# The pattern layer's exact selection as loops instead of unrolled code, with its flags in another PSUM bank and other threshold steps

## The chip, the cores and the metric

The program runs on one core of one Trainium2 chip. The metric is the time of one execution on the device in microseconds. Before the change it is 3680.44 us, the median of 3 runs (3679.26 to 3684.14).

## The reference, cut to what matters

A small vision tower: patch embedding, an attention layer, a layer of eight experts, a memory layer and last the pattern layer, which the change touches. The layers ahead of it end some 2567 us into the span. The pattern layer works on 64 x 144 = 9216 rows (tokens) of 128 numbers. For each row it computes

```
input_acts   = gelu(x @ input_patterns.T)               # 512 numbers; only the 64 largest are kept
process_acts = gelu(kept @ process_input_weights.T)     # 256 numbers; the 128 largest are kept
p_weights    = softmax(the 128 kept)                    # times their rows of process_values: 64 numbers
output_acts  = gelu(agg_value @ output_input_weights.T) # 512 numbers; only the 64 largest are kept
h           += kept @ output_patterns
```

So each row has three selections, of 64 in 512, 128 in 256 and 64 in 512. They are called IN, PROC and OUT here.

## The kernel before, in words

The 9216 rows are 24 chunks of three tiles of 128 rows, one row to a partition. The layer is one function, `patterns`, with a program for each engine, written out in windows: in window j VectorE (DVE) selects PROC of chunk j, IN of chunk j+2 and OUT of chunk j-2, while TensorE (PE), ScalarE (ACT) and GpSimd (POOL) compute the activations and thresholds that later windows select by. There are 28 windows in which DVE works, j = -2 to 25. Windows -3 to 4 are written out, windows 5 to 20 are a loop on each engine (`windows`, L1658) with two windows to a pass and eight passes, and the rest are written out again.

A selection isn't done exactly at first. A threshold is guessed from the row's sum (`TopK`, L1557 on). IN and OUT then correct it twice: ACT counts how many numbers lie above it (`sign`, L1934), POOL moves it by the count's distance from a goal times a step (`refine_once`, `refine_twice`). The goal and the two damping factors of the steps are the numbers in `SEL_IN` and `SEL_OUT`. DVE takes what is above the threshold and climbs down from there through the largest below it until it has 64 (`climb`). It can climb between 0 and 15 numbers, and no quarter of a row may give eight of them; a row outside of that is marked in the tile `far` (L2098). PROC has one correction and four rounds of eight (`select_proc`).

PE sums the marks of the nine tiles over the partitions into nine flags in PSUM (L1886, `FLAGS_AT`), in bank 6 beside the layer's result `FINAL_AT`. Before that matmul PE waits for `far` and for ACT's copy of `FINAL_AT` to `pat_final` (L2009). DVE copies the flags (L2180), adds them up (L2181), takes the largest of each next PROC row (L2189, `best`), loads the sum into a register (L2191) and branches on it (L2192). If it is zero DVE jumps over all of `redone`. If not, it loads the nine flags one by one (L2128) and for each that is set does that tile's selection again, exactly: `full`, k/8 rounds of the eight largest (L2123) and their removal (L2124), 8 rounds for IN and OUT and 16 for PROC. This code is unrolled over tiles and rounds. Behind it a MEMSET (L2202) closes the window; PE's transposes of the next window (L1845) and through them ACT (`pat_probT`, L1963) wait for it. ACT's first work in a window (`pat_neg_best`, L1955) waits for `best`.

Of the kernel before, what the change touches and what calls it, by code (L numbers as in the profile page):

```python
# [16 lines left out]
U32 = mybir.dt.uint32  # L17
ALU = mybir.AluOpType
# [13 lines left out]
NIN, NPROC, NOUT, DPV = 512, 256, 512, 64  # L32
K_IN, K_PROC, K_OUT = 64, 128, 64
# [4 lines left out]
CHUNK = 3 * P  # L38
# [1538 lines left out]

TAKEN = -1.6e38
SEL_IN = TopK(NIN, K_IN, 57, (1.0, 0.7))  # L1580

SEL_PROC = TopK(NPROC, K_PROC, 117, (0.8,), rounds=4, floor=1e-30)
SEL_OUT = TopK(NOUT, K_OUT, 57, (1.0, 0.7))

def patterns(core):
# [4 lines left out]
    nc, hT, dram, bank = core.nc, core.hT, core.dram, core.bank  # L1591
    NT = CHUNK // P
# [7 lines left out]
    PROC_AT = [bank[5][:, 0:NPROC], bank[7][:, 0:NPROC], bank[5][:, 0:NPROC]]  # L1600
    BACK_AT = [bank[5], bank[2], bank[5]]
    FINAL_AT = bank[6][:, 0:CHUNK]
    FLAGS_AT = bank[6][0:1, CHUNK:CHUNK + 3 * NT]
    PROC, IN, OUT = 0, NT, 2 * NT
    with ExitStack() as mem:
        sb = core.tiles("pat", mem)
# [6 lines left out]
        act_in, act_proc, act_out = two("act_in", P, NT * NIN), two("act_proc", P, NT * NPROC), two("act_out", P, NT * NOUT)  # L1613
# [19 lines left out]
        redo = sb("redo", 1, 3 * NT + 1)  # L1633
        carrier, best = sb("carrier", P, 4), sb("best", P, NT)
        top, masked = three_("top", P, 8), three_("masked", P, 8)

        below = three_("below", P, NIN)
        left_proc = three_("left_proc", P, NPROC)
        kept_in, kept_out = sb("kept_in", P, NT * NIN), sb("kept_out", P, NT * NOUT)
        keptT, outT = three_("keptT", P, NIN), three_("outT", P, NOUT)  # L1640
        expo = two("expo", P, NT * NPROC)
        neg_best, prob = sb("neg_best", P, NT), sb("prob", P, NT * NPROC)
        probT, aggT = sb("probT", P, NT * NPROC), sb("aggT", DPV, NT * P)
        psums, rsum = sb("prob_sums", P, NT), sb("rsum", P, NT)
        final = two("final", P, CHUNK)
# [6 lines left out]
        s = {n: core.sem("pat_" + n) for n in names.split()}  # L1652
# [11 lines left out]
        def real(c):  # L1664

            return not isinstance(c, int) or 0 <= c < NCHUNK
# [9 lines left out]
        of = lambda tile, t, width: tile[:, t * width:(t + 1) * width]  # L1676

        with nc.Block() as block:
# [97 lines left out]
            def _(pe):  # L1776
# [3 lines left out]
                def window(j, par):  # L1780
                    odd = 1 - par
                    o, p, i, z = j - 1, j + 1, j + 3, j - 3
# [56 lines left out]
                    if real(o):  # L1839
                        at_least(pe, s["act_out"], NT * o)  # L1840
                        at_least(pe, s["outT"], NT * (z - 1) + 2)
                        for t in range(NT):
                            for c in range(NPROC // P):
                                n = t * NPROC + c * P
# [5 lines left out]
                    if real(o):  # L1850
                        pe.wait_ge(s["probT"], o + 1)
                        for t in range(NT):
                            for c in range(NPROC // P):
                                n = t * NPROC + c * P
# [26 lines left out]
                        finish(2).then_inc(s["fin"], 1)  # L1881
                    if picks(j):
                        pe.wait_ge(s["far"], closed(j))
                        if real(z):
                            pe.wait_ge(s["final"], z + 1)
                        mm(FLAGS_AT, core.ones[:, 0:1], far[:, :], start=True, stop=True).then_inc(s["flags"], 1)  # L1886

                windows(pe, window)
# [125 lines left out]
            def _(dve):  # L2014
                v, tt = nc.vector, nc.vector.tensor_tensor
                chain, again = LocalChain(dve, s["chain"]), LocalChain(dve, s["again"])
# [92 lines left out]
                def weigh(t, par):  # L2109
                    cut = slice(t * NPROC, (t + 1) * NPROC)  # L2110
                    return v.scalar_tensor_tensor(
                        out=prob[:, cut], in0=left_proc[t][:, :], scalar=TAKEN / 2, in1=expo[par][:, cut],
                        op0=ALU.is_lt, op1=ALU.mult, accum_out=psums[:, t:t + 1])

                def invert(t):
                    return v.reciprocal(rsum[:, t:t + 1], psums[:, t:t + 1])

                def full(sel, mark, src):

                    again.begin()  # L2120
                    for r in range(sel.k // 8):
                        from_ = mark if r else src
                        again.link(v.max(top[0][:, :], from_))  # L2123
                        again.link(v.match_replace(mark, top[0][:, :], from_, TAKEN))  # L2124

                def redone(n, body):

                    dve.reg_load(flag, redo[0:1, n:n + 1].bitcast(U32))  # L2128
                    with dve.If_ne(flag, 0):
                        body()  # L2130

                def full_kept(sel, t, tiles, kept):
                    full(sel, below[t][:, :], of(tiles, t, NIN))
                    again.link(v.scalar_tensor_tensor(out=of(kept, t, NIN), in0=below[t][:, :], scalar=TAKEN / 2,
                                                      in1=of(tiles, t, NIN), op0=ALU.is_lt, op1=ALU.mult))

                def full_weights(t, par):
                    full(SEL_PROC, left_proc[t][:, :], of(act_proc[par], t, NPROC))
                    again.link(weigh(t, par))
                    again.link(invert(t))  # L2140

                def window(j, par):
                    odd = 1 - par
                    if not picks(j):
                        return
                    a, b, c = real(j), real(j + 2), real(j - 2)
                    v.memset(carrier[:, 0:1], 0.0)
                    chain.begin()
                    settled = []
                    for part_, there in ((PROC, a), (IN, b), (OUT, c)):  # L2150
                        if not there:
                            settled.append(chain.mark(v.memset(far[:, part_:part_ + NT], 0.0)))
                    if a:
                        settled.append(select_proc(j, par))
                    if b:
                        dve.wait_ge(s["thr_in"], j + 3)
                        dve.wait_ge(s["signs_in"], 3 * NT * (j + 3))
                        settled.append(climb(SEL_IN, act_in[par], ladder_in[par], signs_in[par], cand_in, left_in, stage_in,
                                             checks_in, star_in, togo_in, IN))
                    if c:  # L2160
                        dve.wait_ge(s["thr_out"], j - 1)
                        dve.wait_ge(s["signs_out"], 3 * NT * (j - 1))
                        settled.append(climb(SEL_OUT, act_out[par], ladder_out[par], signs_out[par], cand_out, left_out,
                                             stage_out, checks_out, star_out, togo_out, OUT))
                    chain.after(max(settled))
                    v.memset(carrier[:, 1:2], 0.0).then_inc(s["far"], 1)

                    if b:
                        at_least(dve, s["tr_in"], NT * (j + 2))
                        held = keep(act_in[par], kept_in, star_in)  # L2170
                    if c:
                        at_least(dve, s["tr_out"], NT * (j - 2))
                        held = keep(act_out[par], kept_out, star_out)
                    if a:
                        dve.wait_ge(s["expo"], NT * (j + 1))
                        at_least(dve, s["tr_prob"], j)
                        at_least(dve, s["act_out"], NT * j)
                        summed = [chain.mark(weigh(t, par)) for t in range(NT)]
                    dve.wait_ge(s["flags"], closed(j))
                    v.tensor_copy(redo[:, 0:3 * NT], FLAGS_AT)  # L2180
                    loadable = chain.mark(v.tensor_reduce(redo[:, 3 * NT:3 * NT + 1], FLAGS_AT, AX.X, ALU.add))  # L2181
                    if a:
                        chain.after(summed[-1])
                        for t in range(NT):
                            held = chain.mark(invert(t))
                    if real(j + 1):
                        dve.wait_ge(s["act_proc"], NT * (j + 2))
                        at_least(dve, s["neg_best"], j + 1)
                        v.tensor_reduce(best[:, :], heads(act_proc[odd][:, :], NT), AX.X, ALU.max).then_inc(s["best"], 1)  # L2189
                    chain.after(loadable)  # L2190
                    dve.reg_load(flag, redo[0:1, 3 * NT:3 * NT + 1].bitcast(U32))  # L2191
                    with dve.If_ne(flag, 0):  # L2192
                        chain.after(held)
                        for t in range(NT):
                            if a:
                                redone(PROC + t, lambda: full_weights(t, par))
                            if b:
                                redone(IN + t, lambda: full_kept(SEL_IN, t, act_in[par], kept_in))
                            if c:
                                redone(OUT + t, lambda: full_kept(SEL_OUT, t, act_out[par], kept_out))  # L2200
                    chain.after(held)
                    v.memset(carrier[:, 2:3], 0.0).then_inc(s["window"], 1)  # L2202

# [66 lines left out]
```

## Time and profile before

| | |
|---|---|
| median of the runs shown | 3680.44 us |
| the profiled execution's own time | 3676.21 us |
| its span in the trace | 3674.1 us |
| busy in the span: PE, DVE, ACT, POOL | 78%, 65%, 50%, 18% |
| DVE windows of the pattern layer | 28, from 2566.7 to 3663.2 us |
| tiles selected again in them | 2 of PROC, 3 of IN, 3 of OUT |

The shares are over the whole span. In the last 1100 us DVE is busy 8 or 9 tenths, PE 5 or 6. An idle time is put down in the profile to what ended it; "issue" there means that the engine waited for nothing that the profile shows.

### The profile page before, as it was taken

Reading aid. Unit: us, or ns where it says so; the run is one execution under the profiler, and the core shown is the slowest. Engines: PE = TensorE matmul, PEld = TensorE weight load, DVE = VectorE, ACT = ScalarE, POOL = GpSimd, SP = SyncE. Lnnn points to the kernel's source line nnn. Section 1 sums busy time; section 2 is a strip of 40 time slices with the busy share of each in tenths; the row PEclk is TensorE's granted clock in tenths of the full one; section 3 lists DMA queues with packets and bytes.
Section 4 is the critical chain, followed back from the end, with each engine's and each line's share of the span. In section 5 each row is a group of like instructions: output and inputs, shape, how many; then the busy total and the mean of one; then the engine's idle time right before and its main releaser. Section 6 shows DMA issues by size and latency. Waiting matters only on the chain. (4 is left out here: it accounts for less than half of the span.)

```text
span 3674.1 us, 53973 instructions
## 1 busy us (share of the span) xinstructions
PE 2857.7 (78%) x15668; PEld 2404.6 (65%) x15668; DVE 2370.5 (65%) x7498; ACT 1840.0 (50%) x3923; POOL 660.1 (18%) x912
## 2 busy tenths in 40 slices
PE   8799999999999979999999986885555455656545
PEld 6588888888888868888888874553334344534444
DVE  4366666666666445655556556371778888888886
ACT  1355555555555433443434335513686566767653
POOL 0043343433434300000000000500111111111100
PEclk9799999999999989999999989995767777777776
DMA  8322222222222200000000000000000000000000
GB/s 304 98 67 72 64 64 73 59 74 63 65 72 59 50 35 1 0 0 0 0 0 0 0 6 0 0 0 14 1 4 6 5 5 5 5 5 5 5 5 12
DMA packets 99421, 119.88 MB, mean 33 GB/s; under 512 B 18409, under 2 KB 93425, under 8 KB 98866
## 3 DMA queue, kind: packets, MB, share of 16 engines
q1 hardware_dynamic: 98818, 117.36, 11.5%
q14 instruction: 139, 1.14, 0.1%
q10 hardware_dynamic: 432, 0.85, 0.1%
q8 instruction: 32, 0.52, 0.1%
HBM read 37.93 MB, written 4.72 MB: 12 GB/s over the span
## 5 line engine op out<-in xcount | busy, mean ns | idle before, releaser
L997 ACT ACTIVATE moe_gel<-banks,moe_up_b 128x384 f32<-128x384 f32 x384 | 220.9, 582 | 375.3 <-PE banks L924 375.0
L1053 DVE SCALAR_TENSOR_TENSOR moe_hid<-banks,moe_up_b,moe_gel 128x384 f32<-128x384 f32 x384 | 235.0, 617 | 260.0 <-ACT moe_gel L997 260.0
L547 PE MATMUL banks<-att_u_hi,att_m_lo 128*128 128x288 f32 x1024 | 320.0, 312 | 0.0
L922 PE MATMUL banks<-moe_x_hi,moe_w_lo 128*128 128x384 f32 x768 | 286.8, 373 | 41.1 <-DVE moe_hid L1053 38.2
L548 PE MATMUL banks<-att_u_hi,att_m_hi 128*128 128x288 f32 x1024 | 302.3, 295 | 0.0
L549 PE MATMUL banks<-att_u_lo,att_m_hi 128*128 128x288 f32 x1024 | 302.2, 295 | 0.0
L932 PE MATMUL banks<-moe_w_down,moe_hid 128*128 128x128 f32 x2304 | 290.2, 276 | 1.4
L932 PEld LDWEIGHTS banks<-moe_w_down,moe_hid 128*128 128x128 f32 x2304 | 282.4, 191 | 5.8 <-issue 5.4
L924 PE MATMUL banks<-moe_x_hi,moe_w_hi 128*128 128x384 f32 x768 | 261.9, 341 | 0.0
L923 PE MATMUL banks<-moe_x_lo,moe_w_hi 128*128 128x384 f32 x768 | 261.6, 341 | 0.0
L496 POOL TENSOR_TENSOR att_zs<-att_z 128x576 f32<-128x576 f32 x128 | 201.4, 1595 | 201.5 <-ACT att_z L705 132.4
L1845 PE MATMUL banks<-const,pat_prob 128*128 128x128 f32 x144 | 36.7, 428 | 233.2 <-DVE pat_carrier L2202 233.2
L1835 PE MATMUL banks<-pat_w_out,pat_outT 128*128 128x128 f32 x576 | 117.4, 369 | 122.5 <-ACT pat_outT L1950 122.2
L839 DVE TENSOR_TENSOR att_u_lo<-banks,att_u_hi 128x432 fp32r<-128x432 f32 (+1 forms) x192 | 106.0, 558 | 139.7 <-ACT att_u_hi L745 139.7
L547 PEld LDWEIGHTS banks<-att_u_hi,att_m_lo 128*128 128x128 f32 x1024 | 193.1, 189 | 4.3
L548 PEld LDWEIGHTS banks<-att_u_hi,att_m_hi 128*128 128x128 f32 x1024 | 193.3, 189 | 3.4
L549 PEld LDWEIGHTS banks<-att_u_lo,att_m_hi 128*128 128x128 f32 x1024 | 193.1, 189 | 0.0
L1835 PEld LDWEIGHTS banks<-pat_w_out,pat_outT 128*128 128x128 f32 x576 | 106.1, 275 | 130.6 <-ACT pat_outT L1950 130.4
L922 PEld LDWEIGHTS banks<-moe_x_hi,moe_w_lo 128*128 128x128 f32 x768 | 147.9, 193 | 58.5 <-DVE moe_hid L1053 49.9
L1845 PEld LDWEIGHTS banks<-const,pat_prob 128*128 128x128 f32 x144 | 27.4, 221 | 235.6 <-issue 173.6
L905 POOL TENSOR_TENSOR moe_x_lo<-moe_xn,moe_x_hi 128x384 fp32r<-128x384 f32 x24 | 25.0, 1042 | 801.3 <-ACT moe_x_hi L1030 801.3
L1067 DVE SCALAR_TENSOR_TENSOR moe_acc<-banks,moe_tokw,moe_acc 128x128 f32<-128x128 f32 x504 | 145.8, 345 | 34.2 <-PE banks L932 18.9
(355 smaller groups left out, 7928.3 us busy)
## 6 DMA issues: line engine op xcount, KB each, us to landing
x<-in_x SPq DMA_DIRECT2D x32, 858.0 KB, 4.6
att_kk<-att_k_hi SPq DMA_DIRECT2D x256, 72.0 KB, 2.1
att_kk<-att_k_lo SPq DMA_DIRECT2D x256, 72.0 KB, 2.1
att_qq<-att_q_hi SPq DMA_DIRECT2D x256, 72.0 KB, 2.1
att_qq<-att_q_lo SPq DMA_DIRECT2D x256, 72.0 KB, 2.1
out_tokens<-pat_final SPq DMA_DIRECT2D x24, 192.0 KB, 2.1
fold_w<-in_att_w SPq DMA_DIRECT2D x1, 2048.0 KB, 17.4
moe_w_up<-in_moe_up SPq DMA_DIRECT2D x1, 2048.0 KB
```

Source lines behind the costliest of these rows:

```text
L496: add = lambda out, a, b: nc.gpsimd.tensor_tensor(out, a, b, ALU.add)
L547: mm(out, w["m_lo"][:, m], u_hi[:, of_head(h)], start=h == 0, stop=False)
L548: mm(out, w["m_hi"][:, m], u_hi[:, of_head(h)], start=False, stop=False)
L549: last = mm(out, w["m_hi"][:, m], u_lo[:, of_head(h)], start=False, stop=False)
L922: mm(out, w_lo[:, cut], x_hi[par][:, :], start=True, stop=False)
L923: mm(out, w_hi[:, cut], x_lo[par][:, :], start=False, stop=False)
L924: last = mm(out, w_hi[:, cut], x_hi[par][:, :], start=False, stop=True)
L932: last = mm(bank[4 + e % 2][:, t * P:(t + 1) * P], hid[e % 2][:, c * CHUNK + t * P:c * CHUNK + (t + 1) * P], w_down[:, (2 * e + c) * D:(2 ...
L997: f(gel[c][:, :], bank[2 * c][:, 0:CHUNK], ACT.Gelu_apprx_sigmoid, bias=up_b[:, 4 * e + c:4 * e + c + 1]).then_inc(s["gelu"], 1)
L1053: v.scalar_tensor_tensor(out=hid[e % 2][:, c * CHUNK:(c + 1) * CHUNK], in0=bank[2 * c + 1][:, 0:CHUNK], scalar=up_b1[:, m:m + 1], in1=gel[ ...
L1067: last = v.scalar_tensor_tensor(out=acc[:, cut], in0=src, scalar=w, in1=acc[:, cut], op0=ALU.mult, op1=ALU.add)
L1835: mm(out, outT[t][:, m * P:(m + 1) * P], w_out[:, m * D:(m + 1) * D], start=m == 0, stop=False)
```

## The change

- `full` copies the tile first and then loops over the rounds, with a register count; before, the rounds were written out.
- `redone` loops over the three tiles of a kind, with the flag and the tiles addressed by a register, and there is one such loop for each kind; before, the nine cases were written out.
- The flags are in bank 3, which holds the second tile of the output activations. PE waits for ACT's reading of that (`act_out`) instead of for the copy of the result.
- The steps of IN are damped by 0.9 and 0.5 instead of 1.0 and 0.7, those of OUT by 0.9 and 0.6, and OUT's goal is 55 instead of 57.

```diff
-SEL_IN = TopK(NIN, K_IN, 57, (1.0, 0.7))
+SEL_IN = TopK(NIN, K_IN, 57, (0.9, 0.5))
-SEL_OUT = TopK(NOUT, K_OUT, 57, (1.0, 0.7))
+SEL_OUT = TopK(NOUT, K_OUT, 55, (0.9, 0.6))
...
-    FLAGS_AT = bank[6][0:1, CHUNK:CHUNK + 3 * NT]
+    FLAGS_AT = bank[3][0:1, 0:3 * NT]
...
                         pe.wait_ge(s["far"], closed(j))
-                        if real(z):
-                            pe.wait_ge(s["final"], z + 1)
+                        if real(o):
+                            pe.wait_ge(s["act_out"], NT * o + 2)
                         mm(FLAGS_AT, core.ones[:, 0:1], far[:, :], start=True, stop=True).then_inc(s["flags"], 1)
...
                     again.begin()
-                    for r in range(sel.k // 8):
-                        from_ = mark if r else src
-                        again.link(v.max(top[0][:, :], from_))
-                        again.link(v.match_replace(mark, top[0][:, :], from_, TAKEN))
-
-                def redone(n, body):
-
-                    dve.reg_load(flag, redo[0:1, n:n + 1].bitcast(U32))
-                    with dve.If_ne(flag, 0):
-                        body()
+                    again.link(v.tensor_copy(mark, src))
+                    with dve.Fori(0, sel.k // 8):
+                        again.begin()
+                        again.link(v.max(top[0][:, :], mark))
+                        again.link(v.match_replace(mark, top[0][:, :], mark, TAKEN))
+
+                def redone(base, body):
+
+                    with dve.Fori(0, NT) as t:
+                        dve.reg_load(flag, redo[0:1, bass.ds(t + base, 1)].bitcast(U32))
+                        with dve.If_ne(flag, 0):
+                            body(t)
...
                         chain.after(held)
-                        for t in range(NT):
-                            if a:
-                                redone(PROC + t, lambda: full_weights(t, par))
-                            if b:
-                                redone(IN + t, lambda: full_kept(SEL_IN, t, act_in[par], kept_in))
-                            if c:
-                                redone(OUT + t, lambda: full_kept(SEL_OUT, t, act_out[par], kept_out))
+                        if a:
+                            redone(PROC, lambda t: full_weights(t, par))
+                        if b:
+                            redone(IN, lambda t: full_kept(SEL_IN, t, act_in[par], kept_in))
+                        if c:
+                            redone(OUT, lambda t: full_kept(SEL_OUT, t, act_out[par], kept_out))
```

DVE at the end of a window with all three kinds, before: the branch and the start of the first tile's unrolled rounds (`pat_top` holds the eight largest, `pat_left_proc` the tile).

```order
L2191 TENSOR_LOAD pat_redo
L2192 COMPARE_AND_BRANCH
L2128 TENSOR_LOAD pat_redo
L2129 COMPARE_AND_BRANCH
L121 ISA
L2123 MAX pat_top<-pat_act_proc 128x8
L2124 MATCH_REPLACE pat_left_proc<-pat_top,pat_act_proc 128x256
L2123 MAX pat_top<-pat_left_proc 128x8
```

Behind the branch on the sum (now L2200) the loop over the three tiles begins; this is its body, as far as the branch that closes the loop over the rounds.

```order
L2130 TENSOR_LOAD pat_redo
L2131 COMPARE_AND_BRANCH
L121 ISA
L2121 ISA
L2121 COPY pat_below<-pat_act_proc 128x256
L2122 UNCONDITIONAL_BRANCH
L121 ISA
L2124 MAX pat_top<-pat_below 128x8
L2125 MATCH_REPLACE pat_below<-pat_top,pat_below 128x256
L2122 REGISTER_ALU
L2122 COMPARE_AND_BRANCH
```

Between the branch on the sum and the MEMSET that closes the window there stood 240 instructions in a window with all three kinds, 177 in one with two and 63 in one with a single kind; now there stand 57, 39 and 19. One pass of the window loop is 405 instructions of the listing long, where it was 771.

PE at the end of a window, as a difference: the register count of the wait for `act_out` stands in front of the flags' matmul.

```order
 L1836 MATMUL banks<-const,pat_hs 128x128
 L1883 REGISTER_ALU
+L1885 REGISTER_ALU
 L1886 MATMUL banks<-pat_far,const 1x9
 L91 REGISTER_ALU
```

Nothing else moved on PE, and the listings of ACT and SP are the same as before, POOL's too but for line numbers.

## Rows read from the trace of the kernel before

**Rows 1.** Waits of DVE in the pattern layer: us in total, times, longest.

```profile
DVE pat_carrier L2202 <- issue: 64.4, 23, 6.4
DVE pat_carrier L2147 <- issue: 24.5, 8, 3.8
...
DVE pat_redo L2180 <- PE banks L1886: 15.5, 9, 3.6
...
DVE pat_left_proc L2026 <- issue: 9.9, 8, 1.6
```

**Rows 2.** Waits of PE in the pattern layer, the same columns.

```profile
PE banks L1886 <- ACT pat_final L2009: 61.7, 21, 3.4
```

**Rows 3.** Stretches between L2202 MEMSETs: length, busy us of each engine, clock.

```profile
2702.02:2842.16 140.14, 74.48 (x330) 57.83 (x330) 111.64 (x556) 97.44 (x255) 25.25 (x72) 0.73 0.02 5
2842.16:2899.83 57.67, 23.92 (x110) 18.59 (x110) 48.78 (x229) 29.54 (x77) 8.13 (x20) 0.71 0.02 5
2899.83:3501.18 601.35, 340.44 (x1540) 266.57 (x1540) 516.31 (x2578) 403.59 (x1049) 97.03 (x279) 0.76 0.02 6
3083.91:3123.55 39.64, 24.34 (x110) 19.00 (x110) 33.34 (x177) 28.93 (x76) 6.21 (x20) 0.80 0.02 6
3123.55:3161.72 38.17, 25.07 (x110) 19.78 (x110) 33.57 (x177) 28.79 (x76) 8.19 (x20) 0.77 0.02 6
3501.18:3557.37 56.19, 21.48 (x104) 17.44 (x104) 48.33 (x229) 21.36 (x53) 3.21 (x12) 0.68 0.01 4
3557.37:3638.38 81.01, 58.00 (x240) 43.78 (x240) 57.48 (x314) 46.04 (x112) 6.95 (x28) 0.69 0.03 8
3638.38:3663.24 24.86, 6.71 (x44) 6.18 (x44) 21.55 (x81) 2.24 (x4) 0.00 (x0) 0.64 0.03 10
```

**Rows 4.** First rounds of exact selections: count, ns min/median/max, first and last start.

```profile
L2123 DVE MAX8 pat_top<-pat_act_out x3: 694/694/695, 2788.6 to 3650.1; 128x8 f32<-128x512 f32 x3
...
L2123 DVE MAX8 pat_top<-pat_act_in x3: 694/694/695, 3015.2 to 3237.0; 128x8 f32<-128x512 f32 x3
...
L2123 DVE MAX8 pat_top<-pat_act_proc x2: 428/428/428, 2877.5 to 3534.6; 128x8 f32<-128x256 f32 x2
```

**Rows 5.** DVE's timeline at the end of window 11: start, duration, [idle before].

```profile
3120.03 0.15 DVE L2180 COPY pat_redo<-banks 1x9 f32<-1x9 f32 x1
...
3120.38 0.92 DVE L2189 TENSOR_REDUCE pat_best<-pat_act_proc 128x3 f32<-128x768 f32 x1
3123.55 0.06 DVE L2202 MEMSET pat_carrier<- 128x1 f32 x1 [2.25 <-issue]
```

**Rows 6.** ACT's timeline in window 11, first and last work, and the next window's first.

```profile
3085.86 0.80 ACT L1963 COPY pat_probT<-banks 128x768 f32<-128x768 f32 x1 [1.27 <-PE banks L1845]
...
3117.14 0.47 ACT L2009 COPY pat_final<-banks 128x384 f32<-128x384 f32 x1
3121.33 0.20 ACT L1955 ACTIVATE pat_neg_best<-pat_best 128x3 f32<-128x3 f32 x1 [3.73 <-DVE pat_best L2189]
```

**Rows 7.** The branch at the end of window -2, from the line's view.

```profile
L2192 DVEq COMPARE_BRANCH  x1: 72/72/72, 2596.2 to 2596.2; - x1
```

**Rows 8.** DVE's timeline behind that branch.

```profile
2596.87 0.06 DVE L2202 MEMSET pat_carrier<- 128x1 f32 x1 [1.25 <-issue]
```

**Rows 9.** DVE's timeline of PROC's exact selection in window 6, and behind it.

```profile
2877.46 0.43 DVE L2123 MAX8 pat_top<-pat_act_proc 128x8 f32<-128x256 f32 x1 [0.27 <-issue]
...
2878.45 0.43 DVE L2123 MAX8 pat_top<-pat_left_proc 128x8 f32<-128x256 f32 x1
...
2899.83 0.06 DVE L2202 MEMSET pat_carrier<- 128x1 f32 x1 [6.00 <-issue]
2903.49 0.06 DVE L2147 MEMSET pat_carrier<- 128x1 f32 x1 [3.60 <-issue]
```

**Rows 10.** The experts' loop on DVE: its register and branch instructions.

```profile
L82 DVEq ALU_OP  x11: 40/40/40, 1427.6 to 2137.6; - x11
L82 DVEq COMPARE_BRANCH  x11: 50/56/63, 1427.7 to 2137.7; - x11
```

More of the change, by code:

```diff
@@ L2132, in full_kept @@
+                part_of = lambda tile, t, width: tile[:, bass.ds(t * width, width)]
                 def full_kept(sel, t, tiles, kept):
-                    full(sel, below[t][:, :], of(tiles, t, NIN))
-                    again.link(v.scalar_tensor_tensor(out=of(kept, t, NIN), in0=below[t][:, :], scalar=TAKEN / 2,
-                                                      in1=of(tiles, t, NIN), op0=ALU.is_lt, op1=ALU.mult))
+                    mark, src = below[0][:, :], part_of(tiles, t, NIN)
+                    full(sel, mark, src)
+                    again.link(v.scalar_tensor_tensor(out=part_of(kept, t, NIN), in0=mark, scalar=TAKEN / 2, in1=src,
+                                                      op0=ALU.is_lt, op1=ALU.mult))
@@ L2137, in full_weights @@
                 def full_weights(t, par):
-                    full(SEL_PROC, left_proc[t][:, :], of(act_proc[par], t, NPROC))
-                    again.link(weigh(t, par))
-                    again.link(invert(t))
+                    mark = below[0][:, 0:NPROC]
+                    full(SEL_PROC, mark, part_of(act_proc[par], t, NPROC))
+                    again.link(v.scalar_tensor_tensor(
+                        out=part_of(prob, t, NPROC), in0=mark, scalar=TAKEN / 2, in1=part_of(expo[par], t, NPROC),
+                        op0=ALU.is_lt, op1=ALU.mult, accum_out=psums[:, bass.ds(t, 1)]))
@@ L2142, in window @@
+                    again.link(v.reciprocal(rsum[:, bass.ds(t, 1)], psums[:, bass.ds(t, 1)]))
                 def window(j, par):
```

## The prediction, made before the changed kernel ran

> **What bounds the kernel now.** I read only the pattern layer, since nothing ahead of it changes. First the waits of DVE there [rows 1]: almost nothing that DVE waits for is another engine's work. It waits for "issue" before the closing MEMSET L2202 (64.4 us in 23 windows), at the head of the loop's passes before L2147 (24.5 us, 8 times) and before L2026 (9.9 us, 8 times), and in 9 windows for the flags' matmul (15.5 us, at most 3.6). Then the windows [rows 3]: windows 11 and 12 are 39.64 and 38.17 us long, and DVE is busy in them for 33.34 and 33.57. The difference is those waits. So DVE sets the pace there, and a window lasts some 33.7 us plus its stalls. Third, ACT [rows 6]: in window 11 its work runs from the start of `pat_probT` at 3085.86 to the end of `pat_final` at 3117.61, 31.75 us, then it waits 3.73 us for DVE's `best`. From `pat_neg_best` to `pat_probT` it needs some 2.8 us when it doesn't wait for PE (4.1 there, with 1.28 of waiting). ACT alone could do a window in 31.75 + 2.8 = 34.5 us: close behind DVE, and the floor of whatever DVE gains. Last, the exact selections [rows 4]: three first rounds of OUT, three of IN, two of PROC. Each stops every engine but DVE, since PE waits for L2202.
>
> **The change part by part.**
>
> *Thresholds.* Which tile is selected again is arithmetic on the inputs. I computed the reference's activations of all 9216 rows, moved each row's threshold as the kernel does and counted what is left to climb. With the steps before, the marked tiles are PROC of (chunk, tile) (6,0) and (21,0), IN of (11,0), (11,2) and (16,0), OUT of (2,0), (16,2) and (23,2): two, three and three, as the trace has them [rows 4]. With the new steps PROC's two stay, and no row of IN or OUT is marked: IN has 1 to 13 left to climb (before -3 to 16), OUT 0 to 14 (before -1 to 12). So six exact selections go, in five windows. One is worth some 16 us: 8 rounds, and the loading of the other flags.
>
> *The jump.* With nothing marked DVE jumps over all of `redone`. In window 11 `best` ends at 3121.30 and the MEMSET starts at 3123.55: 2.25 us idle [rows 5]. Window -2 jumps over only 63 listed instructions: its branch at 2596.2 lasts 0.07 and the MEMSET follows at 2596.87, 0.6 us later [rows 7, 8]. The new jump is over 57, or fewer. I take 0.6: it starts before `best` is over and disappears under it. The bounds are 0 gained (the jump as now) and 2.25 a window. The stall before L2026 comes only in windows behind such a jump; I let it go too.
>
> *The flags.* PE waited for `pat_final` 61.7 us in 21 windows, 2.9 each [rows 2]. Now the flags need only `far` and the end of PE's own matmuls; the new wait, for ACT's reading of the output activations, is for something early in ACT's order. The 15.5 us that DVE waited [rows 1] go, but for some 2 in windows where PE waits for something else. Behind the waiting matmul PE has only the next window's work queued, which waits for L2202 in any case; DVE alone waits for the flags. PE's register count costs nothing there.
>
> *The loops.* They run in two windows only, 6 and 21, where PROC's tile stays. Each round now has a register operation, a branch, a jump back and a semaphore's clearing. The first two are 0.04 + 0.06 us [rows 10]: 0.1 is the lower bound. The upper one is 0.6, the jump of rows 7 and 8. I take 0.3, nearer the lower, as the target lies a few instructions back. Beside the 0.99 us of a round as it is (2877.46 to 2878.45 [rows 9]) that makes 16 x 0.3 = 4.8 us, with 0.5 for the copy and 8 other tiles at 0.25 for their branches 2.0: +7.3 us in each of two windows (4 to 12).
>
> *The back edge.* At the head of passes DVE stood idle 24.5/8 = 3.1 us [rows 1]; 3.60 in the first [rows 9]. A pass is now 405 listed instructions where it was 771. The experts' loop, 190 instructions, comes round 11 times [rows 10] without a wait for issue in the list. The new length lies between: bounds 0 and 3.5 us on seven passes. I keep the 3.5, as 405 is over twice the length that runs through. By the experts' row alone the sum would be 13 us lower, which is a rival below.
>
> **The sum**, by the stretches of rows 3, each with its new length:
> - Windows 3 to 5, 140.1 us: the longest wait for flags 3.6, one exact selection 16, three jumps 6.75, and 1.1 of the shorter waits for flags: -27.5. That leaves 112.6, which ACT can do: two windows at its 34.5 and 43.6 for window 3, in which it catches up.
> - Window 6, 57.7: less 1.3 before L2026, and 7.3 more: +6.0.
> - Windows 7 to 20, 601.4, four exact selections among them: DVE needs 33.7, with 3.5 more in seven, on average 35.45, over ACT's 34.5. 14 x 35.4 = 495.6: -105.8.
> - Window 21, 56.2: +7.3.
> - Windows 22 to 24, 81.0: jumps 5.0, flags 1.5: -6.5.
> - Window 25, 24.9: no selection. Its first round began at 3650.1 [rows 4], 11.7 us in, behind the loading of flags; without them I close it at 10.3: -14.6.
> - Windows -2 to 2: ACT is behind there, and what DVE gains it waits for in window 3: -0.4.
>
> Sum -141.5. The profiled execution took 3676.2 us (2.1 beside its span), so 3534.7; the median of the runs is 4.2 above it: **3539 us**.
>
> **The rivals.**
> - *A tile or two stays marked.* The chip's gelu differs from mine in the last digits; OUT has rows with 0 left to climb, and IN with a quarter that gave nearly eight. For: such rows are there. Against: all eight of before come out right. Each costs 8 rounds of 1.5 + 0.3, 1.5 for copy and cut and 6 for the loop over nine flags, some 22 us: 3561.
> - *The back edge is free.* Then 33.7 in all windows of DVE, and ACT's 34.5 decides: 14 x 0.95 = 13 less, 3526. For it speaks the experts' loop.
> - *The jump stays as dear as it is*, since what counts would be that it jumps, not how far. Then 2.2 us stay in the 14 windows, in 22 to 24 and in part in 3 to 5: +40, 3579. Against: rows 7 and 8.
> - *Slower: the smaller steps leave thresholds short.* A smaller step corrects less, so more rows could end outside 0 to 15, each tile 22 us in the new form. From seven marked IN and OUT tiles on (7 x 22 = 154) the gain is used up and the kernel is slower; OUT's new steps with the old goal of 57 would mark just seven by my count. With nine it would be 3539 + 198 = 3737. Against: the goal of 55 lifts the range, and my count with it is none.
> - *It does nothing*: the count of marked tiles stays at six, and the loops at their upper bound eat what the jump gives: 3539 + 6 x 22 + 2 x 5 = 3681.
>
> **How the numbers follow.** Chances: forecast 0.50, a tile or two marked 0.20, free back edge 0.17, dear jump 0.08, slower 0.03, nothing 0.02. No change within 0.2% is about 7 us, what a measurement of this kernel can tell. Only the last two cases aren't faster: faster 0.95, same 0.02, slower 0.03. The free back edge with loops at their lower bound (2 x 3 less) gives 3520; one tile marked with the loops at their upper bound (2 x 5 more) 3571, and I end at 3570. That leaves out the dear jump and the cases below it, 0.13, and some of two marked tiles.
>
> **What would show it.** Of the exact rounds the changed trace should have only those over 256 columns, 2 x 16, in windows 6 and 21, none over 512. The MEMSET that closes a window should have no idle time for issue above 0.3 us where `best` stands ahead of it. PE's wait of the flags' matmul for `pat_final` should be gone. Windows 7 to 20 should last some 495 us, long and short ones in turn, 37 and 34; if all are near 34.5 the back edge is free. A round of PROC should take 1.3 us. A MAX8 over 512 columns in the exact selection, or a window over 50 us other than 6 and 21, would show the count wrong.

## The result and the profile after

The changed kernel takes **3517.93 us** (median of 4 runs, 3512.71 to 3525.09) where the kernel before takes 3680.44: ratio **0.9558** [0.9539, 0.9578]. The forecast was 3539 us with a range of 3520 to 3570. The direction and most of the mechanism came out as forecast; the gain, 162.5 us, is larger than the 141.5 of the sum, and the time lies 2 us below the range.

The profiled execution took 3515.38 us. The pattern layer is now 949.4 us long, from the issue of its first load at 2561.7 to the last work at 3511.1; before it was 1105.4. First DVE's waits in the layer: us in total, times and longest.

```profile
DVE pat_kept_out L2104 <- PE banks L1827: 25.7, 7, 12.2
DVE pat_carrier L2155 <- issue: 18.8, 7, 3.1
DVE pat_carrier L2209 <- issue: 15.1, 2, 7.6
DVE pat_top L2124 <- DVE pat_below L2125: 12.0, 30, 0.4
DVE pat_redo L2188 <- PE banks L1886: 5.8, 8, 2.2
```

Against [rows 1]: the closing MEMSET (L2202, now L2209) waited 64.4 us for issue in 23 windows and now waits in two, the two in which a PROC tile is selected again. The stall before L2026 (9.9 us) is gone, but for 0.2. The flags cost 5.8 us where they cost 15.5. The head of a pass (L2147, now L2155) still waits in all seven, 2.7 us on average. Before it was 3.5: of the 24.5 us in [rows 1], 24.3 lie at the seven heads. The waits of L2124 are the 30 gaps between the loop's rounds.

What moves during these stalls is a queue named q14, which carries instructions: packets of 8 KB, with MB and share behind the count. The first two rows are the whole span, before and after. Below are the head of a pass before (3084.2 to 3087.73) and after (3013.88 to 3016.54), and the jump at the end of window 11 before (3121.30 to 3123.55).

```profile
q14 instruction: 139, 1.14, 0.1%
q14 instruction: 88, 0.72, 0.1%
...
q14 instruction: 2, 0.02, 2.1%
q14 instruction: 1, 0.01, 1.3%
...
q14 instruction: 1, 0.01, 1.4%
```

Before, 22 of the 23 stalls ahead of the closing MEMSET have such a packet, and all seven heads have one or two. After the packet of window 11's jump has moved (3122.18) it takes 1.4 us until DVE goes on. That DVE waits for its instructions is a reading of this order in time.

PE's waits in the layer, same columns.

```profile
PE banks L1845 <- DVE pat_carrier L2209: 132.5, 24, 36.6
...
PE banks L1886 <- DVE pat_carrier L2174: 7.0, 3, 3.2
```

The flags' matmul L1886 had waited 61.7 us for `pat_final` in 21 windows [rows 2]; now it waits for DVE's `far` alone, three times.

The stretches between closing MEMSETs, which answer to [rows 3] line by line: length, busy us of PE, PEld, DVE, ACT and POOL, PE's granted clock, DMA share, GB/s.

```profile
2693.96:2809.75 115.79, 72.33 (x330) 55.55 (x330) 98.79 (x534) 96.11 (x257) 21.28 (x76) 0.79 0.02 4
2809.75:2874.64 64.89, 23.75 (x110) 18.58 (x110) 48.41 (x231) 32.58 (x85) 5.68 (x20) 0.69 0.02 7
2874.64:3361.66 487.02, 333.83 (x1540) 258.85 (x1540) 462.84 (x2480) 395.88 (x1045) 103.30 (x279) 0.83 0.02 6
3013.83:3050.22 36.39, 22.34 (x110) 17.32 (x110) 33.36 (x180) 28.68 (x76) 6.51 (x20) 0.85 0.04 12
3050.22:3083.05 32.83, 25.07 (x110) 19.75 (x110) 32.69 (x179) 26.86 (x71) 7.81 (x20) 0.80 0.00 0
3361.66:3425.25 63.59, 18.94 (x104) 15.00 (x104) 48.44 (x231) 23.47 (x58) 2.64 (x12) 0.70 0.02 7
3425.25:3493.44 68.19, 50.28 (x240) 38.77 (x240) 56.73 (x314) 45.90 (x112) 8.10 (x28) 0.78 0.02 7
3493.44:3503.46 10.02, 5.34 (x44) 4.81 (x44) 9.28 (x57) 2.14 (x4) 0.00 (x0) 1.00 0.13 40
```

Windows 7 to 20 (third line) went from 601.35 to 487.02. DVE's own work there fell by only 53.5 us of these 114.3, most of it four exact selections. The other 61 us were waits. In window 12 (32.83 us) DVE is busy for all but 0.14.

DVE's timeline in window 6 and around window 11: start, duration, idle before.

```profile
2848.92 0.43 DVE L2124 MAX8 pat_top<-pat_below 128x8 f32<-128x256 f32 x1 [0.40 <-DVE pat_below L2125]
...
2850.27 0.43 DVE L2124 MAX8 pat_top<-pat_below 128x8 f32<-128x256 f32 x1 [0.40 <-DVE pat_below L2125]
...
2874.64 0.06 DVE L2209 MEMSET pat_carrier<- 128x1 f32 x1 [7.55 <-issue]
...
3013.82 0.06 DVE L2209 MEMSET pat_carrier<- 128x1 f32 x1
...
3016.54 0.06 DVE L2155 MEMSET pat_carrier<- 128x1 f32 x1 [2.66 <-issue]
...
3049.00 0.15 DVE L2188 COPY pat_redo<-banks 1x9 f32<-1x9 f32 x1
...
3049.34 0.92 DVE L2197 TENSOR_REDUCE pat_best<-pat_act_proc 128x3 f32<-128x768 f32 x1
...
3050.21 0.06 DVE L2209 MEMSET pat_carrier<- 128x1 f32 x1
```

The MEMSET at 3050.21 follows `best` with no idle time where it had stood 2.25 us behind it [rows 5]: the jump is hidden. At 3016.54, the head of a pass, DVE still stands idle. The first three lines answer to [rows 9]: a round of PROC's exact selection lasts 1.35 us, with a gap of 0.40, where it lasted 0.99, and behind the loops DVE idles 7.55 us where it was 6.00. The exact rounds are those of two PROC tiles alone, as this view of the line shows (ns min, median, max; first and last start).

```profile
L2124 DVE MAX8 pat_top<-pat_below x32: 427/428/429, 2844.8 to 3415.7; 128x8 f32<-128x256 f32 x32
```

ACT's timeline from window 11 to 13, which answers to [rows 6]:

```profile
3013.98 0.21 ACT L1955 ACTIVATE pat_neg_best<-pat_best 128x3 f32<-128x3 f32 x1
...
3046.64 0.47 ACT L2009 COPY pat_final<-banks 128x384 f32<-128x384 f32 x1
3050.30 0.20 ACT L1955 ACTIVATE pat_neg_best<-pat_best 128x3 f32<-128x3 f32 x1 [3.19 <-DVE pat_best L2197]
...
3084.25 0.47 ACT L2009 COPY pat_final<-banks 128x384 f32<-128x384 f32 x1
3084.61 0.22 ACT L1955 ACTIVATE pat_neg_best<-pat_best 128x3 f32<-128x3 f32 x1
```

ACT and DVE now take turns. In the window with the pass's head (11) ACT waits 3.19 us for `best`; in the other (12) it doesn't wait, and starts 1.5 us after `best` was done at 3083.1.

### The profile page after: what moved, and what is told of

Its sections match the earlier page's. It is cut to its first block and busy times, and to the rows that moved or that the text cites. A ratio compares the mean times of both kernels' runs of the same rounds, so it can differ in the third digit from the quotient of the medians.

```text
span 3513.2 us, 53901 instructions
## 1 busy us (share of the span) xinstructions
PE 2835.3 (81%) x15668; PEld 2383.9 (68%) x15668; DVE 2290.0 (65%) x7351; ACT 1830.6 (52%) x3923; POOL 659.5 (19%) x912
## 5 line engine op out<-in xcount | busy, mean ns | idle before, releaser
L578 PE MATMUL banks<-att_scores,att_xtok 128*128 128x432 f32 (+1 forms) x384 | 165.8, 518 | 0.0
L1805 PE MATMUL banks<-pat_w_proc,pat_keptT 128*128 128x256 f32 x576 | 151.8, 410 | 12.9 <-ACT pat_keptT L1902 12.9
```

What stands on the lines that cost most here:

```text
L578: mm(out, tok, sc[img][:, h0 * L:h1 * L], start=True, stop=False)
```

## The experiments

Lengths below are those of the profiled executions. The layer was 1105.4 us before and 949.4 after.

### The parts alone: thresholds, loops, flags

The thresholds alone (the four new numbers of `SEL_IN` and `SEL_OUT` in the kernel before):

```diff
-SEL_IN = TopK(NIN, K_IN, 57, (1.0, 0.7))
+SEL_IN = TopK(NIN, K_IN, 57, (0.9, 0.5))
-SEL_OUT = TopK(NOUT, K_OUT, 57, (1.0, 0.7))
+SEL_OUT = TopK(NOUT, K_OUT, 55, (0.9, 0.6))
```

> The kernel before with the new goals and steps alone (unrolled code, flags in bank 6). Theory: the six exact selections of IN and OUT are worth what their windows are longer by, 16 + 29 + 16.6 + 16.1 + 14.5 = 92 us, and nothing else changes, so some 3588 us; the exact rounds left are 2 x 16 over 256 columns; the stall before L2202 stays at 2.2 us a window. Rival: the long windows let ACT catch up, and without them DVE waits for the flags instead, in most windows: 10 to 15 us of the gain come back, 3600.

3584.98 us, 0.9744 [0.9728, 0.976]; layer 1014.6, so -90.8. Windows 7 to 20 fell from 601.4 to 540.2, for four exact selections: 15.3 each, where the forecast took 16.

The loops alone (the changed kernel with the old thresholds and the old flags):

```diff
-SEL_IN = TopK(NIN, K_IN, 57, (0.9, 0.5))
+SEL_IN = TopK(NIN, K_IN, 57, (1.0, 0.7))
...
-    FLAGS_AT = bank[3][0:1, 0:3 * NT]
+    FLAGS_AT = bank[6][0:1, CHUNK:CHUNK + 3 * NT]
```

> The changed kernel with the old goals and steps and the flags in bank 6: the loops alone, with all eight exact selections. Theory: the loop form costs 7.4 us in each of the two PROC windows and some 5.6 for a tile of IN or OUT, 45 in all, and the shorter jump gives 2.2 us in some 18 windows, some 40, partly lost to the wait for the copy of the result: 3675 to 3690, about no change. Rival: the short jump and the shorter pass of the loop are the greater part of what the whole change gained: 3630 or less.

3683.83 us, 1.0015 [1.0005, 1.0024]; layer 1109.5. By themselves the loops bring nothing: what the short jump gives, eight exact selections in loops take. Against the kernel without flags (below), which differs by the thresholds, windows 7 to 20 are 590.3 to 504.3: four selections at 21.5 us, the forecast's 22.

The flags alone (bank 3 and the wait for `act_out`, in the kernel before):

```diff
-    FLAGS_AT = bank[6][0:1, CHUNK:CHUNK + 3 * NT]
+    FLAGS_AT = bank[3][0:1, 0:3 * NT]
...
-                        if real(z):
-                            pe.wait_ge(s["final"], z + 1)
+                        if real(o):
+                            pe.wait_ge(s["act_out"], NT * o + 2)
```

> The kernel before with the flags in bank 3 alone. Theory: DVE waited 15.5 us for the flags, of which some 12 go: 3668. Rival: DVE's windows are set by its own work in 19 of 28, and what it doesn't wait for here it waits for later: 3677, hardly to be told from no change.

3664.2 us, 0.9957 [0.994, 0.9973]; layer 1093.4, so -12.0, near the 13.5 that the forecast counted.

### The changed kernel without the flags' move

```diff
-    FLAGS_AT = bank[3][0:1, 0:3 * NT]
+    FLAGS_AT = bank[6][0:1, CHUNK:CHUNK + 3 * NT]
...
-                        if real(o):
-                            pe.wait_ge(s["act_out"], NT * o + 2)
+                        if real(z):
+                            pe.wait_ge(s["final"], z + 1)
```

> The changed kernel with the flags back in bank 6, behind the copy of the result. Theory: in the changed kernel ACT is as slow as DVE, so the flags would come only after ACT's last copy, and ACT's next work would wait 1.7 us for best behind them: windows 7 to 20 at some 36.2 instead of 34.8 us, 20 to 28 us in all, 3538 to 3546. Rival: the flags are worth what DVE waited for them before, at most 15.5: 3528 or less.

3551.18 us, 0.9652 [0.9635, 0.9669]; layer 980.1. Both expected times were too low: in the changed kernel the flags are worth 30.8 us, not 12. From thresholds alone (1014.6) the loops bring 34.5, where without the thresholds they brought nothing. The parts don't add.

Where the 30.8 lie: 17.3 in windows 7 to 20, 7.9 in 22 to 24, 4.7 in 3 to 5. First DVE's waits in windows 7 to 20 of this kernel.

```profile
DVE pat_carrier L2155 <- issue: 19.3, 7, 3.1
DVE pat_redo L2188 <- PE banks L1886: 17.5, 7, 3.2
```

Seven windows wait 2.5 us each for the flags, every other one. The timeline at the end of one of them, ACT, PE and DVE, in the order of time:

```profile
3030.49 0.45 ACT L2009 COPY pat_final<-banks 128x384 f32<-128x384 f32 x1
3031.09 0.20 PE L1886 MATMUL banks<-pat_far,const 128*1 128x9 f32 x2 [3.34 <-ACT pat_final L2009]
3031.33 0.15 DVE L2188 COPY pat_redo<-banks 1x9 f32<-1x9 f32 x1 [2.77 <-PE banks L1886]
3031.68 0.92 DVE L2197 TENSOR_REDUCE pat_best<-pat_act_proc 128x3 f32<-128x768 f32 x1
3032.63 0.20 ACT L1955 ACTIVATE pat_neg_best<-pat_best 128x3 f32<-128x3 f32 x1 [1.69 <-DVE pat_best L2197]
```

It is a ring: ACT's last work of a window releases PE's flags, these DVE's copy and `best`, and `best` ACT's first work of the next window. ACT pays for its own lateness with 1.69 us more. In the new bank the flags are ready earlier and ACT goes on at once (3084.61 in the trace after). Before, this cost little, as DVE was late by its jump and ACT early.

### The same kernel again, and without the back edge

The changed kernel once more, as the measure for the versions of this and the next part:

> The changed kernel once more, beside the three that follow. The layers ahead of the pattern layer ended 10 us apart in the profiles so far; if that is chance, its pattern layer begins later here than at 2561.7 us, and the time is 3515 to 3525 with the same lengths of windows 7 to 20, some 487 us.

3521.66 us (3520.84 to 3526.76), 0.9575 [0.9562, 0.9588]. Its layer is 949.1 us, 0.3 from the first profile, but it begins at 2568.3 instead of 2561.7. The layers ahead, which the change doesn't touch, shift the whole by some microseconds from run to run.

The window loop of DVE written out, so that there is no back edge (no jump back to the head of a pass):

```diff
-                windows(dve, window)
+                for j in range(FIRST_WINDOW, LAST_WINDOW + 1):
+                    window(j, j % 2)
```

> The changed kernel with DVE's windows 5 to 20 written out, so that DVE has no back edge; the other engines keep their loop. Theory: the idle time at the head of seven passes, 2.6 us each, goes, but ACT needs some 34.3 us a window and takes over: windows 7 to 20 shrink from 34.8 to 34.3 on average, 7 us. Rival: DVE alone sets the pace, and all of 7 x 2.65 = 18.5 us comes out.

3515.33 us, 0.9551 [0.9538, 0.9564]. Windows 7 to 20 go from 485.8 to 479.7 (first line; windows 11 and 12 under it):

```profile
2881.38:3361.04 479.66, 332.16 (x1540) 256.93 (x1540) 460.00 (x2478) 394.11 (x1041) 90.17 (x279) 0.84 0.02 6
3013.81:3047.66 33.85, 23.89 (x110) 18.09 (x110) 32.90 (x178) 27.02 (x73) 5.82 (x20) 0.80 0.02 6
3047.66:3082.69 35.03, 24.18 (x110) 18.92 (x110) 32.83 (x178) 28.81 (x77) 5.77 (x20) 0.85 0.02 6
```

Taking away 19.2 us of DVE's stalls gains 6.2 us. DVE now waits 13.6 us in 10 windows for PE's transposes (L2104), behind ACT, and ACT never waits for `best`. Windows 12 to 20 take 34.8 us on average, near the 34.5 that the forecast took for ACT. But that pace isn't ACT's work alone: ACT waits there for PE, 55.3 us in the nine windows or 6.1 each, and in windows 8 to 10, which take 33.0 to 33.3, only 4.4 each. Why PE answers later from then on isn't shown.

### Rounds written out again

PROC's rounds without a loop; IN's and OUT's keep it:

```diff
-                    with dve.Fori(0, sel.k // 8):
-                        again.begin()
+                    if sel is not SEL_PROC:
+                        with dve.Fori(0, sel.k // 8):
+                            again.begin()
+                            ...
+                        return
+                    for r in range(sel.k // 8):
```

> The changed kernel with PROC's 16 exact rounds written out inside the loop over the tiles; IN and OUT keep their loop. Theory: the 0.36 us of a round's loop go, 2 x 16 x 0.36 = 11.5 us less, in windows 6 and 21 alone; the jump, now over 83 listed instructions, stays hidden. Rival: a jump over 83 instructions costs more than it hides, 1 to 2 us in each of 14 windows, and eats the gain.

3517.13 us, 0.9562 [0.9549, 0.9575]. Windows 6 and 21 are 5.1 us shorter each, as expected, but windows 7 to 20 are 6.2 longer (492.0 to 485.8): a pass is 457 instructions, and its head waits 24.3 us in seven passes instead of 19.2. Six of the seven now have two instruction packets, where the changed kernel has one at each head.

Both together, PROC's rounds and the windows written out:

> Both of the last two together. Theory: the gains add, 7 + 11.5: some 3500. Rival: DVE sets the pace, 18.5 + 11.5: 3488.

3508.28 us (3504.38 to 3513.56), 0.9532 [0.9519, 0.9545]; layer 935.3. Theory and rival were both too low. It is the fastest version that keeps the exact selection. Windows 6 and 21 keep what PROC's rounds gave (59.1 and 58.3), and windows 7 to 20 are 483.6: better than the 485.8 with the loop, but 3.9 short of the 479.7 with the windows alone written out. With the windows alone written out, those of 34 us and more begin at 12; here they begin at 10. Why they begin earlier was not settled.

The rounds of all three kinds written out, in the loop over windows:

```diff
-                    with dve.Fori(0, sel.k // 8):
-                        again.begin()
+                    for r in range(sel.k // 8):
```

> The changed kernel with the exact rounds of all three kinds written out inside the loop over the tiles: the jump over them is over 103 listed instructions in a full window instead of 57. Theory: a jump's price grows with its length, 0.5 us at 57 and under 3 at 177; at 103 it is still some 1 us and best hides most of it: windows of 33.0 become 33.3 to 33.6, and the two PROC windows give back 11, in all within 6 us of the changed kernel. Rival: beyond some length every jump costs the full 2.8 us: the even windows become 35.2, and the time 3535.

3519.79 us, 0.9572 [0.9556, 0.9588]. With nothing left of IN and OUT to select, the round loops are worth nothing in this kernel: 103 skipped instructions are still jumped over under `best`, and the 497 of a pass stall 24.1 us in seven.

### Is DVE or ACT the bound of the written-out windows?

Two MEMSETs of 512 columns at the start of each window, in the kernel with the windows written out:

```diff
                     chain.begin()
+                    for _ in range(2):
+                        chain.link(v.memset(extra[:, :], 0.0))
```

> The changed kernel with DVE's windows written out, as before, and two MEMSETs of 128x512 in each window, each waited for, that serve nothing: DVE gets longer by their time. Theory: without a back edge ACT sets the pace from window 11 on, 34.8 us a window, and DVE has some 1.5 us to spare there: as long as the two take less than that, windows 12 to 20 stay at 34.8 on average, and only those before, where DVE is first, get longer. Rival: DVE sets the pace, and every window gets longer by the full time.

3531.71 us, 0.961 [0.9594, 0.9626]. In windows 7 to 20, where 14 times 1.1 us = 15 were added to DVE, the time grew by 3.9; windows 12 to 20 didn't grow (34.6 on average). So DVE isn't the bound there and has about 1 us to spare; ACT waits for `best` three times in them, 1.7 us in all. That ACT with its waits for PE is the bound is what is left, read from the traces: no run changed the work of either. But windows 22 to 24 grew by 6.8, which three times 1.1 doesn't explain; window 24 alone went from 17.42 to 22.69. The last experiment takes that up.

The branch and the exact selection left out, so that PROC's two tiles keep the result of the quick selection:

```diff
-                    dve.reg_load(flag, redo[0:1, 3 * NT:3 * NT + 1].bitcast(U32))
-                    with dve.If_ne(flag, 0):
-                        ...
```

> The changed kernel without the branch and the exact selection behind it: the two PROC tiles keep what the quick selection found. One pass of DVE's loop is then 290 listed instructions instead of 405. Theory: windows 6 and 21 are 31 and 31 us shorter, 62 us: 3458; and if it is the pass's length that makes the back edge stall, the 2.65 us at the head of a pass become shorter or vanish, with ACT at 34.3 a window then: 3451. Rival: a back edge over several hundred instructions stalls in any case, 2.65 as now: 3458, with long and short windows in turn.

3460.68 us, 0.9422 [0.9406, 0.9439]. Windows 6 and 21 lose 30.6 and 30.8 us: that is the price of what is left of exact selection. A pass is some 290 instructions, and its head still waits 2.4 us, nearer the rival than the theory:

```profile
DVE pat_carrier L2155 <- issue: 16.5, 7, 2.6
```

### PE's clock in window 24

Stretches of 3 us at the start of window 24, the changed kernel first (window 24 begins at 3475.73):

```profile
3475.73:3478.00 2.27, 1.27 (x10) 1.03 (x11) 2.20 (x8) 0.80 (x1) 0.00 (x0) 1.00 0.29 87
3478.00:3481.00 3.00, 2.44 (x14) 1.56 (x13) 3.00 (x21) 0.56 (x2) 0.00 (x0) 1.00 0.00 0
3481.00:3484.00 3.00, 2.56 (x12) 1.23 (x10) 1.93 (x25) 2.57 (x7) 0.22 (x1) 1.00 0.00 0
```

PE has the upper of its two levels, 2.4 GHz. In the kernel without the flags' move, whose window 24 begins at 3507.42, it has the lower, 1.2 GHz:

```profile
3507.42:3510.00 2.58, 1.58 (x7) 1.18 (x7) 2.51 (x10) 0.80 (x1) 0.00 (x0) 0.50 0.03 5
3510.00:3513.00 3.00, 2.79 (x12) 2.38 (x12) 3.00 (x23) 0.18 (x1) 0.00 (x0) 0.50 0.00 0
```

Matmuls L1845 to the first of L1827 take 11.81 us in the kernel before (1.54 + 2.82 + 5.48 + 1.97) and 6.33 after (0.88 + 1.52 + 2.84 + 1.09), and DVE waits for them there: window 24 is 23.80 us before and 17.71 after. In the thirteen traces so far PE had paused 1.71 to 6.63 us before this window's first matmul where it ran at half (six of them, the run with MEMSETs among them) and 0.71 to 1.48 where it ran at full (seven). To lengthen the pause and nothing else, three MEMSETs of 512 columns before one closing MEMSET:

```diff
                     chain.after(held)
+                    if isinstance(j, int) and j == 23:
+                        for i in range(3):
+                            v.memset(part_of(extra, i, NIN), 0.0)
                     v.memset(carrier[:, 2:3], 0.0).then_inc(s["window"], 1)
```

> The changed kernel with three MEMSETs of 512 columns (0.48 us each in the run before with MEMSETs) in front of the MEMSET that closes window 23, and nowhere else: PE's pause before its first matmul of window 24 grows from 1.1 to about 2.5 us. In thirteen traces so far PE was granted 0.50 of its clock from there on where it had paused 1.71 us or more (window 24 lasts 22 to 24 us), and its full clock where it had paused 1.48 or less (17 to 18 us). Theory: it is the pause that decides on the clock, and the clock on the length. Then window 23 lasts 1.4 us longer, window 24 some 5 to 6 us longer with PE at 0.50 in its first half, the layer 956 us and the kernel about 3525. Rival: the shorter window 24 came from the flags in their new bank, and the clock only goes with it. Then window 24 stays at 17.7 us, the layer is 951 and the kernel about 3520.

3529.23 us, 0.9587 [0.9571, 0.9603]; layer 955.9, as the theory has it. Window 23 is 1.6 us longer, window 24 22.13 us instead of 17.71. PE's timeline at its start:

```profile
3484.50 0.20 PE L1887 MATMUL banks<-pat_far,const 128*1 128x9 f32 x2
3487.39 0.88 PE L1846 MATMUL banks<-const,pat_prob 128*128 128x128 f32 x6 [2.70 <-DVE pat_carrier L2213]
3489.16 2.32 PE L1856 MATMUL banks<-pat_probT,pat_w_val 128*64 128x128 f32 x12 [0.89 <-ACT pat_probT L1964]
3492.04 5.48 PE L1866 MATMUL banks<-pat_w_ow,pat_aggT 64*128 64x512 f32 x6 [0.56 <-ACT pat_aggT L1971]
```

With a pause of 2.70 us the clock falls during the second line, and the third takes 5.48 us instead of 2.84. The 1.6 us of pause cost 4.4 us more than their own length. The theory stands, though it had put window 24 at 5 to 6 us longer: the bank of the flags is the new one in this run, as it is in two of the six other traces at half, and the pause decides.

## Why the prediction came out as it did

**Right.** The count of marked tiles: PROC's two stay, the six of IN and OUT go. The jump: hidden under `best`, no idle time left. The loops: +7.2 and +7.4 us in windows 6 and 21, forecast +7.3 for each (window 6 with 1.3 taken off for L2026, which didn't show). The flags' wait of PE for `pat_final` is gone. Windows 7 to 20 come in long and short ones, so the back edge isn't free. Neither the dear jump nor any tile left marked came true.

**By stretches**, forecast and measured: windows -2 to 2 135.0 and 132.2; 3 to 5 112.6 and 115.8; 6 63.7 and 64.9; 7 to 20 495.6 and 487.0; 21 63.5 and 63.6; 22 to 24 74.5 and 68.2; 25 10.3 and 10.0; behind it 8.7 and 7.7. Together the layer is 14.5 us shorter than forecast. The first two cancel, 247.6 and 248.0 together. Ahead of window 3 DVE gained 3.2 us, where 0.4 was taken; in windows 3 to 5 it then waited 15.0 us for PE's transposes (L2104) instead of 9.8.

**The step that failed is the sum**, in two of its terms: what DVE needs in windows 7 to 20, and PE's clock in windows 22 to 24, which was put at nothing. *Windows 7 to 20* were 8.6 us too long. "DVE needs 33.7, with 3.5 more in seven": it needs 32.8 to 33.2 in most of the short ones, and the head of a pass costs 2.7, not 3.5. Why DVE's own work is shorter than the 33.34 and 33.57 of [rows 3] isn't shown. For the head the forecast kept the stall of a pass nearly twice as long. In the eleven traces with the loop, the 46 stalls with one instruction packet last 2.2 to 3.2 us and the 31 with two last 3.4 to 3.9; before, six of seven have two, and after, none has. So the size of the stall goes with the number of packets; the length of a pass alone doesn't order it (3.5 us with 457 instructions, 3.4 with 497, 3.5 with 771). The 3.1 us a head of the forecast's working is the 24.5 divided by eight; the eighth wait, of 0.2, isn't behind a jump back. The rule of the Trainium skill (Runtime: NRT & Kernel Launch, Instruction fetch mechanics) that a branch out of the instructions held waits for a fetch agrees with the stall at 405; that it is there at 290 too, of which two blocks of 256 could hold all, the rule doesn't exclude, as such a pass can lie across three.

*Windows 22 to 24* were 6.3 us too long: jumps 5.0 and flags 1.5 were taken, and windows 22 and 23 gave 6.7 together (57.22 to 50.48), but window 24 gave another 6.1. With PE's clock at full, its matmuls take 5.5 us less (11.81 to 6.33). The row of the stretch shows a granted clock of 0.69 [rows 3]; the forecast made nothing of it and took PE's durations for fixed, where they hung on a pause that the change shortened.

The remaining 6.5 us of the 21 by which the forecast was too high aren't the change's. The layers ahead ended 4.8 us earlier in this profile than in that of before (the layer begins at 2561.7 instead of 2566.6, and at 2568.3 in the same kernel's second profile), and the median lies 2.5 us above the profiled execution where 4.2 was taken. The range ended at 3520 because its lower end took the back edge as free and the loops as cheap, and allowed nothing for the layers ahead.

**What the forecast had by luck.** The 13.5 us it counted for the flags are near what they are worth alone (12.0). In the changed kernel they are worth 30.8, some 6 of which lie in window 24, where the clock fell without them. The sum still came near because it set windows 7 to 20 from DVE's and ACT's own work, without the ring, and so held the flags' part without naming it.

**What stays open.** That DVE isn't the bound of the written-out windows from 12 on is shown; that ACT with its waits for PE is, was read from the traces. That the loop's short windows take less than ACT's 34.5 because ACT can work ahead in the long ones was not tried by itself, and in the written-out windows 7 to 10 ACT kept up with 33.0 to 33.3 without long ones.

## What to carry to other kernels

Rare code behind a branch has a price also when it isn't run, if the jump over it is long: loop it, and leave it where other work covers the jump. Look for rings: a flag that waits for an engine's last work of a step, and releases that engine's first work of the next, costs little while another engine is late and much once that engine is fast, so parts tried alone mislead. And where an engine's clock was at half in a stretch, a shorter pause ahead of it can give back more than its length.

## What the runs showed of the hardware

- A jump forward over 57 to 103 instructions of the listing was over, to within 0.3 us, when the `best` ahead of it (0.92 us) was; over 240 it left DVE idle for 2.25 us behind that in window 11, and one packet of the instruction queue moved in that time.
- The jump back to the head of a pass left DVE idle 2.4 us with some 290 instructions to a pass, 2.7 with 405, 3.5 with 457, 3.4 with 497 and 3.5 with 771. With one instruction packet it was 2.2 to 3.2 us, with two 3.4 to 3.9, also within one kernel (2.90 and 3.44 to 3.76 before).
- A round of two instructions in a loop cost 0.36 us more than written out, with a gap of 0.40 us.
- PE's clock, at full before a pause of 2.70 us, fell to half some 2 us after the pause ended; after 1.07 us it was at full for the next 8 us.
